# One-row routing spreads in the second expert layer, and four score banks for the last batch, in a two-layer gated attention and expert kernel

## The diff under test

Layer 1's table has one row for each expert, written by one transfer of 8 rows. A spread of a unit is one transfer for each expert that the unit touches: two in the 6 units that hold a border between experts, one in the others, each reading one row for all its partitions. In the last batch of each layer the scores of the four groups go to four banks, the two of `ps` and the last two of `pm`, and a tile's four score products are issued before the values of the tile before, where two were issued before it and two behind.

```diff
+def spans_of(l, u):
+    if l == 0:
+        return [(2 * u + i, F0 * i, F0 * i + F0) for i in range(2)]
+    cuts = sorted({128 * u, 128 * u + 128} | {e * I1 for e in range(E1) if 128 * u < e * I1 < 128 * u + 128})
+    return [(lo // I1, lo - 128 * u, hi - 128 * u) for lo, hi in zip(cuts, cuts[1:])]
+
+def spread_by(l, u):
+    return 16 * sum(len(spans_of(l, v)) for v in range(u % RING, u + 1, RING))
...
+        def score_bank(b, n):
+            if b < B - 1:
+                return ps[:, n % 2, :]
+            return (ps[:, 0, :], ps[:, 1, :], pm[:, 2, :], pm[:, 3, :])[n % J]
...
-                    pool.wait_ge(m["wb_in"][slot], landed(u, slot, RING, 16 * SPREADS[l]))
+                    pool.wait_ge(m["wb_in"][slot], spread_by(l, u))
...
-                    if n >= 2:
+                    if b == B - 1 and t == 0 and g >= 2:
+                        pe.wait_ge(s["max_taken"], 2 * QUADS * B)
+                    elif b == B - 1 and t >= 1:
+                        pe.wait_ge(s["probs_ready"], n - 3)
+                    elif n >= 2:
                         pe.wait_ge(s["probs_ready"], n - 1)
...
                         scores(b, t, 0)
                         scores(b, t, 1)
+                        if b == B - 1:
+                            scores(b, t, 2)
+                            scores(b, t, 3)
+                            weigh(*((b, t - 1) if t >= 1 else (b - 1, KEY_TILES - 1)))
+                            beside(b, t)
+                            continue
...
-                    if l == 0:
-                        for i in range(2):
-                            sp.dma_start(wb[slot][64 * i:64 * i + 64, :],
-                                         scratch[0][bass.ds(u * 2 + i, 1), :].broadcast_to([64, TOK]))\
-                                .then_inc(m["wb_in"][slot], 16)
-                    else:
-                        sp.dma_start(wb[slot][:], scratch[1][bass.ds(u * 16, 16), :].unsqueeze(1)
-                                     .broadcast_to([16, 8, TOK])).then_inc(m["wb_in"][slot], 16)
+                    for row, lo, hi in spans_of(l, u):
+                        sp.dma_start(wb[slot][lo:hi, :], scratch[l][row:row + 1, :].broadcast_to([hi - lo, TOK]))\
+                            .then_inc(m["wb_in"][slot], 16)
...
-                    per = UNITS1 * STRETCHES[1] // E1
-                    sp.dma_start(scratch[1].rearrange("(e s) t -> e s t", s=per),
-                                 wT[0:E1, :].unsqueeze(1).broadcast_to([E1, per, TOK])).then_inc(m["w_out"], 16)
+                    sp.dma_start(scratch[1], wT[0:E1, :]).then_inc(m["w_out"], 16)
```

More of the change, by code:

```diff
@@ L61 @@
 UNITS1 = E1 * I1 // 128
-STRETCHES = [128 // F0, 16]
-SPREADS = [2, 1]
 RING = 4
+def spans_of(l, u):
[5 more added lines that the diff above has]
+    return 16 * sum(len(spans_of(l, v)) for v in range(u % RING, u + 1, RING))
 MAX_W = 482
@@ L846, in exp_group @@
                         act.wait_ge(s["pv_done"], b * KEY_TILES + (t - 1))
-                    nc.scalar.activation(probs[t % 2][0:r, g * GQ:(g + 1) * GQ], ps[0:r, n % 2, 0:GQ], ACT.Exp,
+                    nc.scalar.activation(probs[t % 2][0:r, g * GQ:(g + 1) * GQ], score_bank(b, n)[0:r, 0:GQ], ACT.Exp,
                                          scale=SCALE).then_inc(s["probs_ready"], 1)
@@ L1162, in scores @@
                         pe.wait_ge(s["mrow_in"][b % 2], landed(b, b % 2, 2, 16))
-                    if n >= 2:
+                    if b == B - 1 and t == 0 and g >= 2:
[3 more added lines that the diff above has]
+                    elif n >= 2:
                         pe.wait_ge(s["probs_ready"], n - 1)
-                    rows = (128, 97)[l]
-                    mm = nc.tensor.matmul(ps[0:r, n % 2, 0:GQ], kst[b % 2][0:rows, g, t * KEY_TILE:t * KEY_TILE + r],
+                    rows, dst = (128, 97)[l], score_bank(b, n)[0:r, 0:GQ]
+                    mm = nc.tensor.matmul(dst, kst[b % 2][0:rows, g, t * KEY_TILE:t * KEY_TILE + r],
                                           qst[b % 2][0:rows, g * GQ:(g + 1) * GQ], start=True, stop=(l == 1),
@@ L1170, in scores @@
                     if l == 0:
-                        mm = nc.tensor.matmul(ps[0:r, n % 2, 0:GQ].rearrange("p (j q) -> p j q", q=S)[:, :, MASK_ROWS:S],
+                        mm = nc.tensor.matmul(dst.rearrange("p (j q) -> p j q", q=S)[:, :, MASK_ROWS:S],
                                               ident_b[0:r, 0:r],
@@ L1587 @@
     out = nc.dram_tensor("out_dram", (B, S, D), F32, kind="ExternalOutput").ap()
-    scratch = [nc.dram_tensor(f"routing{l}", (STRETCHES[l] * (UNITS0, UNITS1)[l], TOK), F32, kind="Internal").ap() for l in range(2)]
+    scratch = [nc.dram_tensor(f"routing{l}", ((E0 + 2, E1)[l], TOK), F32, kind="Internal").ap() for l in range(2)]
     flamingo(nc, aps, out, scratch)
```

## The computation

```python
for l in range(2):
    # 16 heads of 8; layer 0 adds a mask, layer 1 multiplies the attention by a gate per key
    x = x + tanh(g_xattn[l]) * attention_l(layernorm(x), ctx)
    x = x + tanh(g_ffn[l]) * moe_l(layernorm(x))

# layer 0: 64 experts of width 64, top 8 of 4 groups, capacity 128, and a shared expert
# layer 1: 8 experts of width 352, top 2
w_te = einsum('tk,tke->te', top_w, onehot)          # routing weight of token t for expert e
h = silu(einsum('th,eih->tei', x, gate_w)) * einsum('th,eih->tei', x, up_w)
y = einsum('tei,ehi,te->th', h, down_w, w_te)
```

## The kernel as it stood

| | |
|---|---|
| time, median of 3 runs | 1056.97 us (1054.69 to 1059.21) |
| time of the profiled execution | 1066.47 us |
| its span | 1064.7 us |
| mean granted TensorE clock | 0.886 |
| TensorE busy (matmul) | 923.6 us, 87% |
| VectorE busy | 750.2 us, 70% |
| ScalarE busy | 571.0 us, 54% |
| GpSimd busy | 310.4 us, 29% |
| chain that ended last | PE 63%, DVE 14%, POOL 6%, ACT 6%, DMA 5%, issue 4% |

### One profiled run, no edit

How to read it: one execution, slowest core, us unless ns; L and a number is a source line. 1 busy time by engine, 2 the same in 40 slices (tenths; PEclk the granted TensorE clock), 3 DMA queues, 4 the chain that set the end, 5 groups by cost and what they waited for, 6 DMA issues and landing times.

```text
span 1064.7 us, 24592 instructions
## 1 busy us (share of the span) xinstructions
PE 923.6 (87%) x9812; PEld 636.5 (60%) x9812; DVE 750.2 (70%) x1420; ACT 571.0 (54%) x1214; POOL 310.4 (29%) x276
## 2 busy tenths in 40 slices
PE   4469899999999987699997679999999998842996
PEld 3126566666666664588885246666656666532885
DVE  6677677777776718579997966887887782042996
ACT  1315456656566665256663135667666666521664
POOL 2600302112112100157773502143224221002764
PEclk9559899999999998599998658999999997665999
DMA  6670404034032110466550620441343131016652
GB/s 151 115 162 2 110 5 114 30 86 114 29 86 60 28 32 2 128 172 171 166 153 21 158 64 17 98 114 44 72 113 92 24 85 31 2 17 134 166 161 54
DMA packets 49007, 90.01 MB, mean 85 GB/s; under 512 B 21816, under 2 KB 32252, under 8 KB 48892
## 3 DMA queue, kind: packets, MB, share of 16 engines
q1 hardware_dynamic: 48892, 88.44, 34.8%
HBM read 47.32 MB, written 1.75 MB: 46 GB/s over the span
## 4 chain that ended last, share of the span: by engine, by line
PE 63%; DVE 14%; POOL 6%; ACT 6%; DMA 5%; issue 4%; SPq 1%; POOLq 0%; DVEq 0%; ACTq 0%
PE ps L1167 20%; PE po L1188 16%; PE pm L1137 9%; POOL tmpf L771 6%; PE pc L1102 5%; PE ps L1171 4%; PE pc L1115 4%; DVE vaug L533 3%; DVE qsel L524 3%; ACT qsel L941 3%; DMA routing<-vaug 2%; DVE mx_part L420 2%; DVE junk L423 2%; ACT probs L847 1%; DMA wts<-in_experts 1%
## 5 line engine op out<-in xcount | busy, mean ns | idle before, releaser
L847 ACT ACTIVATE probs<-ps 121x400 f32<-121x400 f32 (+1 forms) x768 | 347.7, 502 | 162.1 <-PE ps L1171 92.0
L1167 PE MATMUL ps<-qst,kst 128*121 128x400 f32 (+3 forms) x768 | 301.3, 457 | 15.7 <-ACT probs L847 14.2
L420 DVE TENSOR_REDUCE mx_part<-pm 100x2 f32<-100x964 f32 x192 | 213.6, 1158 | 58.3 <-PE pm L1137 57.6
L1167 PEld LDWEIGHTS ps<-qst,kst 128*121 128x121 f32 (+3 forms) x768 | 140.0, 193 | 108.5 <-ACT probs L847 71.0
L1274 PE MATMUL pm<-qsel,qst 128*128 128x400 f32 x660 | 159.3, 366 | 40.3 <-DVE qsel L524 36.5
L423 DVE CUSTOM_DVE_ANT_0 junk<-pm,negq 100x964 bf16<-100x964 f32 x128 | 143.6, 1159 | 61.8 <-PE pm L1137 61.7
L1188 PE MATMUL po<-probs,vaug 121*32 121x100 f32 x6144 | 182.3, 262 | 1.3 <-ACT probs L847 1.3
L1188 PEld LDWEIGHTS po<-probs,vaug 121*32 121x32 f32 x6144 | 137.7, 114 | 52.6 <-issue 50.1
L1137 PE MATMUL pm<-khi,qbd 32*100 32x482 f32 x768 | 133.9, 488 | 35.8 <-DVE mx_part L420 12.7
L1274 PEld LDWEIGHTS pm<-qsel,qst 128*128 128x128 f32 x660 | 123.5, 197 | 58.8 <-DVE qsel L524 57.7
L771 POOL TENSOR_TENSOR tmpf<-vaug,wb 128x400 f32<-128x400 f32 x55 | 68.5, 1245 | 227.7 <-DMA wb<-routing 166.0
(11 more groups left out here) (179 smaller groups left out, 897.9 us busy)
## 6 DMA issues: line engine op xcount, KB each, us to landing
kst<-khi SPq DMA_DIRECT2D x128, 180.5 KB, 4.0
wb<-routing SPq DMA_DIRECT2D x66, 200.0 KB, 3.8
ctxT<-in_ctxT SPq DMA_DIRECT2D x16, 722.0 KB, 4.3
kst<-klo SPq DMA_DIRECT2D x64, 180.5 KB, 3.9
wts<-in_experts SPq DMA_DIRECT2D x55, 192.0 KB, 3.7
wb<-routing SPq DMA_DIRECT2D x22, 400.0 KB, 4.1
qsel<-qhi SPq DMA_DIRECT2D x16, 100.0 KB, 2.4
kst<-kst SPq DMA_DIRECT2D x7, 180.5 KB, 3.5
```

Source lines behind the costliest of these rows:

```text
L420: ins = nc.vector.tensor_reduce(parts[:, 2 * i:2 * i + 2, j, x], bank, AX, ALU.max)
L847: nc.scalar.activation(probs[t % 2][0:r, g * GQ:(g + 1) * GQ], ps[0:r, n % 2, 0:GQ], ACT.Exp, scale=SCALE).then_inc(s["probs_ready"], 1)
L1167: mm = nc.tensor.matmul(ps[0:r, n % 2, 0:GQ], kst[b % 2][0:rows, g, t * KEY_TILE:t * KEY_TILE + r], qst[b % 2][0:rows, g * GQ:(g + 1) * GQ ...
```

## Expected

The prediction put both changed places, layer 1's routing table and the last batches, on the path to the end. 20.8 + 9 + 3 = 32.8 us off 1056.97 gave 1024 us, range 1012 to 1035.

## Measured

Run time went down by 3.2%.

The kernel after takes 1023.5 us (median of 4 runs, 1018.15 to 1027.23), the kernel before 1057.05 us (4 runs, 1054.69 to 1059.21): a ratio of 0.968, 95% interval 0.963 to 0.973. Beside each other in a later set of runs on one chip the two took 1022.39 and 1062.02 us, a ratio of 0.964 (0.960 to 0.968). Two runs of this document, one of before in that later set and one of the kernel with four banks in layer 1 only, were slow ones, over 1.5% longer than the fastest of their kernel, and the medians leave them out. The profiled execution of after has a span of 1019.9 us, 44.8 us less than that of before; the one of before was a long one of its kind (1066.47 us against a median of 1057.05) and the one of after a short one (1021.7 against 1023.5), so about 11 us of that difference are not the change.

What follows compares the result with a forecast made beforehand.

Steps and rivals of the forecast that it cites:

- The routing write: Layer 1's routing table write and wait for first spreads: 27.98 becomes about 7.2 us, a gain of 20.8 us.
- strongest case against itself: Layer 1's spreads: 128 partitions reading one DRAM row land slowly, 1.8 us more per unit, about 1064 us; slower 0.02.
- Layer 1's last batch: Four banks: from 46 us to about 30 if the clock holds, about 43 if low; gain taken 9 us.
- TensorE run through with four banks: Last batches: TensorE runs a tile's four scores, then the values, instead of alternating with ScalarE's exponentials; layer 1 work 27.7 us.
- Layer 0's last batch: Clock already high, 4.6 of 39 us idle; only the earlier start of VectorE's routing counts: 3 us.
- the sum of 32.8 us: Whole kernel: 20.8 for the write, 9 and 3 for the last batches, off 1056.97 us, about 1024.

## Looking back

### Why the prediction was right

The main cause is the routing write of layer 1. It stored 44 copies of 8 rows from SBUF to DRAM, 24.06 us, and with the first spreads behind it 28.06 us in which the engines soon ran out of other work (TensorE was busy 0.03 us of the 19.5 us from 952 us on); with one copy the write takes 1.64 us and the wait 5.27 us. Put alone into the kernel before, the one-row table gave a ratio of 0.978, some 20 to 23 us. The second cause is the four score banks in the last batch of each layer: alone they gave a ratio of 0.983, 16 to 18 us. With the banks in layer 1 only, 11 to 14 us of this were there; for layer 0 the traces show 4.4 us.

Point by point:

- The routing write. The prediction took the wait from 27.98 us down to 7.2, after layer 0's write and first spreads; measured was 5.27 us. Layer 0's write has two transfers, and its first spread was issued 2.8 us after it (440.0 - 437.22), layer 1's 1.66 us (927.62 - 925.96). The term was 20.8 us, measured 22.8 in the traces. The write's time goes with the copies: 6.73 us for 11 of them, 23.48 us for 44 split over four transfers. The Trainium skill says on the page "DMA: Bandwidth & Descriptors", section "Why a DMA increments its semaphore by 16 and not by 1", that the number of DMA engines a transfer uses is the largest up to 16 that divides the slowest dimension of both sides. By that rule 8 partitions give 8 of 16 engines; the trace agrees, with a DMA share of 0.47 while nothing but this write ran.
- The spreads. The prediction's strongest case against itself was that 128 partitions reading one DRAM row land late. They didn't: 3.6 us to landing against 4.1 us, and the stage from the first weighing to the end took 88.7 us against 88.8.
- Layer 1's last batch. The prediction scaled TensorE's work by the clock to 27.7 us, so about 30 us at a high clock or 43 at a low one, against 46 before. It took a gain of 9 us and called that nearer to high, though it is the middle of 3 and 16. TensorE's work was put too high: with four banks at a granted clock of 0.99 it was busy 24.07 us in a batch of 26.22. The batch went from 43.54 us at a granted clock of 0.65 to 28.68 at 0.88, a gain of 14.9 us in the profiled executions. Two other executions with the old two banks and no added work took 37.82 and 38.01 us, so the profiled one of before was a long one in this place. From 38 to 28.7 us is 9.3 us, and by runs on one chip four banks there gave 10.6 us at the ratios and 13.7 by the medians. The direction held; which clock would come was a guess, and that 9 us came close is in part luck. In no execution did four banks take anything near 43 us: they took 26.05 to 30.18.
- What the banks themselves do. With matmuls of zeros added on TensorE, which nobody needs, the old two banks took 34.04 us at a granted clock of 1.00; four banks without them took 26.22 us at 0.99. So 8 us are the waits between two banks, and about 4 us more (38 to 34) were the clock. At full clock a tile went from 2.63 us with two banks to 2.25 with four and the old order, and to 1.75 with all four scores first. The prediction had TensorE run through with four banks and set the time; the trace agrees: in three tiles of the kernel after TensorE was busy 5.23 of 5.23 us, ScalarE 5.06.
- What lets the clock fall was only in part shown. In the profiled execution of before it fell behind TensorE's wait of 2.07 us for ScalarE's table loads, in that of after behind the same wait of 1.49 us. With the one-row table alone it was at 1.2 GHz before the batch began (a granted clock of 0.50 from 894.0 to 895.6 us, the batch begins at 895.64), and in two executions with four banks it stayed at 0.99 and 1.00 through that wait of 1.5 us.
- Layer 0's last batch. The prediction named the routing on VectorE, 14.6 us in the path of the last output, as what caps the gain, and put it at 3 us. The batch itself shrank by 7.6 us, TensorE then waited 3.32 us for VectorE, and 4.4 us stayed. With the tokens turned and their logits formed two tiles earlier the wait for VectorE went (TensorE waited 0.70 us for the copy of the sums on ScalarE), and this stretch was 3.1 us shorter. In the times that gain is not clear: a ratio to before of 0.964, where the change alone has 0.968 and 0.964.

The mechanism was right: a bare wait for the write, the waits between two banks, and VectorE's routing as the cap in layer 0. That the sum of 32.8 us met the 33.5 us of the first medians is closer than its terms deserve: each was a little low (20.8, 9 and 3 us against 22.8, 9.3 to 14 and 4.4), and in the later runs beside each other the ratio of 0.964 makes the change worth 38 us. The 44.8 us between the two profiled executions would have been a worse guide to the time than the sum was.

### What to carry to other kernels

A table that only feeds a later broadcast should be written once and multiplied by the reads: every copy in the write cost the same time (0.52 us here for 8 rows of 3.2 KB from 8 partitions), and splitting it into more transfers bought nothing. When banks fall idle at the end of a loop, use them to let the producer run a whole tile ahead, and issue the products that feed the other engine before those that need its last result: here the order alone took a tile from 2.25 to 1.75 us. Then look at what hides beside the loop: a batch that gets 7.6 us shorter meets the next chain, here VectorE's routing, and starting that chain two tiles earlier made the stretch up to the routing write 3.1 us shorter.

### What the runs showed of the hardware

- The granted clock of a stretch of unchanged code differed from run to run: layer 1's last batch with two banks had 0.65, 0.76 and 0.77 in three executions (43.54, 38.01, 37.82 us), with four banks in the new order 0.81 to 1.00 (30.18 to 26.05 us). In the profiled execution of before TensorE's longest wait in this batch was 2.07 us, while ScalarE changed its tables, and the clock fell to the level of 1.2 GHz behind it (0.55 from 892 to 904 us). With 10 matmuls of zeros ahead of that wait, of which 1.29 us were left, and 2 in each tile the batch had 1.00 in two executions. The page "TensorE: Matmul & The Clock Gate" of the Trainium skill, section "What's actually happening", says that the lower clock is the default and activity lifts it. The runs with added matmuls agree, 1.00 in all three executions; but two of the seven executions with four banks and none added had 0.99 and 1.00 as well.
- A DMA write from 8 partitions to DRAM moved 44 x 8 x 3200 bytes in 24.06 us, 46.8 GB/s, in one transfer, and in 23.48 us, 48.0 GB/s, in four.
- 128 partitions that read one DRAM row of 3200 bytes had their 400 KB after 3.6 us (median of 13), and 128 that read 16 rows after 4.1 us (median of 18).
